# Making the joined product of queries and keys two groups ahead, at the last step of a group

### What does this kernel compute?

```python
def _L1_attn_ref(x, W_qkv, W_o):                 # x: (4, 512, 256), normalised
    qkv = jnp.einsum('bsd,de->bse', x, W_qkv)
    q, k, v = jnp.split(qkv, 3, axis=-1)
    q, k, v = (to_heads(q), to_heads(k), to_heads(v))          # 16 heads of 16
    attn = jnp.einsum('bhqd,bhkd->bhqk', q, k) / math.sqrt(HEAD_DIM)
    attn = attn + alibi_bias(seq_len, N_HEADS)[None] + causal_mask(seq_len)[None, None]
    attn = jax.nn.softmax(attn, axis=-1)
    y = jnp.einsum('bhqk,bhkd->bhqd', attn, v)
    y = y.transpose(0, 2, 1, 3).reshape(bsz, seq_len, n_embd)
    return jnp.einsum('bsd,de->bse', y, W_o)
...
x = x + _L1_attn_ref(_layernorm(x, axis=-1), L1_attn_W_qkv, L1_attn_W_o)
x = x + _L1_ffn_ref(_layernorm(x, axis=-1), L1_ffn_Wg, L1_ffn_w1, L1_ffn_w2)   # router, top 2 of 8, two matrices
```

### What was edited?

The product is made at the end of a group's last step, and for the group after next; the first two products are made ahead of all steps. The splitting follows on ScalarE and VectorE. Side work moves up to two steps earlier, mostly one, since the bank is taken at the last step. The two weight loads are issued after the moves of the second group.

```diff
-        def steps(step, side):
+        def steps(step, side, late):
             for n in range(0, UNITS, 2):
                 G, at = n // GU, n % GU // 2
                 step(n, G, at)
                 if G >= NG:
                     side(G // NG - 1, (G % NG, at))
+                late(G, at)
...
 # sync: the loads of w1 and w2 leave the start, and stand behind the moves of group 1
+                    if G == 1:
+                        sp.dma_start(w1[:, :, :], ins["w1"][0]...).then_inc(first_loaded, 16)
+                        sp.dma_start(w2[:, :, :], ins["w2"][0]...).then_inc(first_loaded, 16)
...
 # gpsimd
                 copy_low(0)
+                copy_low(1)
...
-                    if G + 1 < GROUPS:
+                    if 2 <= G + 1 < GROUPS:
                         copy_low(G + 1)
...
 # tensor
-                    if at == 0 and G + 1 < GROUPS:
-                        ...
-                        queries_keys(G + 1)
...
-                    if at == 4 and G >= NG:
+                    if at == 3 and G >= NG:
                         pe.wait_ge(normed, G)
+                def late(G, at):
+                    if at == 7 and G + 2 < GROUPS:
+                        b, g = G // NG - 1, G % NG
+                        pe.wait_ge(normed, G)
+                        if b >= 0 and g == 0:
+                            pe.wait_ge(x_added, 2 * b + 2)
+                        if b >= 0 and g == 1:
+                            pe.wait_ge(logit_out, b + 1)
+                        if b >= 0 and g == 2:
+                            pe.wait_ge(before_out, b + 1)
+                        queries_keys(G + 2)
...
                 queries_keys(0)
+                pe.wait_ge(low_out, 1)
+                queries_keys(1)
                 scores(0)
-                steps(step, side)
+                steps(step, side, late)
...
 # scalar (vector alike, with lows for highs)
-                    if at == 0 and G + 1 < GROUPS:
-                        highs(G + 1)
+                def late(G, at):
+                    if at == 7 and G + 2 < GROUPS:
+                        highs(G + 2)
```

More of the change, by code:

```diff
@@ L1484, in _ @@
                 sp.dma_start(w_g[:, :, :], ins["w_g"].rearrange("(c p) k -> p c k", p=P)).then_inc(gate_loaded, 16)
-                sp.dma_start(w1[:, :, :], ins["w1"][0].rearrange("(c p) f -> p c f", p=P)).then_inc(first_loaded, 16)
-                sp.dma_start(w2[:, :, :], ins["w2"][0].rearrange("(c p) d -> p c d", p=P)).then_inc(first_loaded, 16)
                 outv = out.rearrange("b (t p) d -> p (b t) d", p=P)
@@ L1495, in _ @@
                         sp.dma_start(half_slot(high, G, j, 1), half_slot(high, G, j, 0)).then_inc(queries_moved, 16)
+                    if G == 1:
+                        sp.dma_start(w1[:, :, :], ins["w1"][0].rearrange("(c p) f -> p c f", p=P)).then_inc(first_loaded, 16)
+                        sp.dma_start(w2[:, :, :], ins["w2"][0].rearrange("(c p) d -> p c d", p=P)).then_inc(first_loaded, 16)
                     if G % NG == 2 and G > NG:
@@ L1704, in step @@
                         turn_back(G - 1)
-                    if at == 4 and G >= NG:
+                    if at == 3 and G >= NG:
                         pe.wait_ge(normed, G)
+                def late(G, at):
[9 more added lines that the diff above has]
+                        queries_keys(G + 2)
                 def side(b, at):
+                    if at == (0, 3):
+                        turn_y(b, 0, ps_qk)
                     if at == (0, 4):
-                        turn_y(b, 0, ps_qk)
+                        turn_y(b, 1, ps_qk)
                     if at == (0, 5):
-                        turn_y(b, 1, ps_qk)
+                        project(b, 0, ps_qk)
                     if at == (0, 6):
-                        project(b, 0, ps_qk)
-                    if at == (0, 7):
                         project(b, 1, ps_qk)
+                    if at == (1, 3):
+                        turn_x(b, 0, ps_qk)
                     if at == (1, 4):
-                        turn_x(b, 0, ps_qk)
+                        turn_x(b, 1, ps_qk)
                     if at == (1, 5):
-                        turn_x(b, 1, ps_qk)
-                    if at == (1, 6):
                         route(b, ps_qk)
-                    if at == (2, 4):
+                    if at == (2, 3):
                         count(b, ps_qk)
                 queries_keys(0)
+                pe.wait_ge(low_out, 1)
+                queries_keys(1)
                 scores(0)
-                steps(step, side)
+                steps(step, side, late)
                 mixes(UNITS // HG - 1)
@@ L1802, in side @@
                 def side(b, at):
+                    if at == (0, 3):
+                        copy_y(b, 0, ps_qk)
                     if at == (0, 4):
-                        copy_y(b, 0, ps_qk)
-                    if at == (0, 5):
                         copy_y(b, 1, ps_qk)
-                    if at == (1, 2):
+                    if at == (1, 1):
                         root(b)
+                    if at == (1, 3):
+                        copy_x(b, 0, ps_qk)
                     if at == (1, 4):
-                        copy_x(b, 0, ps_qk)
-                    if at == (1, 5):
                         copy_x(b, 1, ps_qk)
-                    if at == (2, 0):
+                    if at == (1, 7):
                         exps_of_gates(b)
+                def late(G, at):
+                    if at == 7 and G + 2 < GROUPS:
+                        highs(G + 2)
                 act.wait_ge(row_scaled, 1)
                 highs(0)
+                highs(1)
                 exps(0)
                 exps(1)
-                steps(step, side)
+                steps(step, side, late)
                 copy_mixes(GROUPS - 1)
@@ L1981, in step, with late @@
                         norms(G - 1)
-                    if at == 0 and G + 1 < GROUPS:
-                        lows(G + 1)
                 def side(b, at):
+                    if at == (0, 5):
+                        add(b, 0, ps_qk)
                     if at == (0, 6):
-                        add(b, 0, ps_qk)
-                    if at == (0, 7):
                         add(b, 1, ps_qk)
-                    if at == (1, 1):
+                    if at == (1, 0):
                         statistics(b)
-                    if at == (1, 3):
+                    if at == (1, 2):
                         normalise(b)
+                    if at == (1, 5):
+                        take_logits(b, ps_qk)
                     if at == (1, 6):
-                        take_logits(b, ps_qk)
-                    if at == (1, 7):
                         highest(b)
+                    if at == (2, 0):
+                        number(b)
                     if at == (2, 1):
-                        number(b)
+                        code(b)
                     if at == (2, 2):
-                        code(b)
+                        gates(b)
                     if at == (2, 3):
-                        gates(b)
+                        place(b, ps_qk)
                     if at == (2, 4):
-                        place(b, ps_qk)
-                    if at == (2, 5):
                         slots(b)
+                def late(G, at):
+                    if at == 7 and G + 2 < GROUPS:
+                        lows(G + 2)
                 dve.tensor_scalar(row_scale[:, :], lo_rows[:, :], 1.0 - scale, scale, ALU.mult, ALU.add).then_inc(row_scaled, 1)
@@ L2012, in _ @@
                 for h in range(H1):
-                    if h == HG:
-                        lows(0)
+                    if h in (HG, 2 * HG):
+                        lows(h // HG - 1)
                     dve.tensor_scalar(biases[:, h, :], distance[:, :], float(slopes[h]), None, ALU.mult).then_inc(biased, 1)
```

### Where does the old version spend its time?

The page is one execution under the profiler, slowest core; times in us unless marked ns, Lnnn a source line. Parts: engine busy times, 40 slices in busy tenths (PEclk is TensorE's granted clock), DMA queues, the critical chain, the costliest instruction groups (busy, mean ns, idle before and its releaser), DMA issues. The chain is left out here.

```text
span 1917.5 us, 31445 instructions
## 1 busy us (share of the span) xinstructions
PE 1736.9 (91%) x11414; PEld 1448.1 (76%) x11414; DVE 1103.0 (58%) x2724; ACT 881.3 (46%) x1852; POOL 744.5 (39%) x628
## 2 busy tenths in 40 slices
PE   6799999999999799999999999958888885699997
PEld 4678788788888678888888888845556564698987
DVE  3777667777777654444444444456676674354443
ACT  3667666766767332323233333216776563122221
POOL 2445544644555343434344444331120202155454
PEclk9899999999999799999999999988988787799999
DMA  5200000000000142322222221110011111333332
GB/s 157 105 1 2 1 1 2 2 1 2 1 2 1 55 110 79 86 87 86 87 86 86 85 87 62 45 50 15 16 49 26 36 28 49 113 101 95 93 94 22
DMA packets 91744, 100.84 MB, mean 53 GB/s; under 512 B 19775, under 2 KB 68288, under 8 KB 91592
## 3 DMA queue, kind: packets, MB, share of 16 engines
q1 hardware_dynamic: 77252, 86.94, 14.8%
q0 software_dynamic: 7296, 8.47, 2.2%
q10 hardware_dynamic: 7044, 3.43, 0.7%
HBM read 77.91 MB, written 17.47 MB: 50 GB/s over the span
## 5 line engine op out<-in xcount | busy, mean ns | idle before, releaser
L318 POOL TENSOR_TENSOR l_probs<-l_probs,l_inverses 128x512 f32<-128x512 f32 x256 | 260.8, 1040 | 297.0 <-DVE l_inverses L793 297.0
L1211 POOL TENSOR_TENSOR e_scaled<-e_gate,e_weight 128x512 f32<-128x512 f32 x132 | 170.7, 1294 | 344.6 <-ACT e_gate L1142 339.7
L1311 DVE TENSOR_TENSOR e_hidden<-psum,e_scaled 128x512 f32<-128x512 f32 x132 | 91.2, 691 | 318.3 <-POOL e_scaled L1211 318.1
L1142 ACT ACTIVATE e_gate<-psum 128x512 f32<-128x512 f32 x132 | 78.9, 598 | 401.7 <-PE psum L1023 401.6
L780 DVE TENSOR_REDUCE l_neg_max<-psum 128x2 f32<-128x1024 f32 x128 | 156.3, 1222 | 83.5 <-PE psum L478 83.0
L648 ACT CAST l_probsT_hi<-psum 128x512 fp32r<-128x512 f32 x256 | 139.4, 596 | 78.6 <-PE psum L486 78.4
L639 ACT ACTIVATE l_probs<-psum,l_neg_max 128x512 f32<-128x512 f32 x256 | 175.1, 698 | 0.6 <-DVE l_neg_max L780 0.6
L786 DVE TENSOR_TENSOR l_probsT_lo<-psum,l_probsT_hi 128x512 fp32r<-128x512 f32 x256 | 163.7, 674 | 12.1 <-ACT l_probsT_hi L648 12.0
L1023 PE MATMUL psum<-e_xT_hi,e_w_hi 128*128 128x512 f32 x528 | 166.4, 397 | 1.9 <-DVE e_hidden L1311 1.9
L1023 PE MATMUL psum<-e_xT_lo,e_w_hi 128*128 128x512 f32 x528 | 167.8, 399 | 0.0
L1023 PE MATMUL psum<-e_xT_hi,e_w_lo 128*128 128x512 f32 x528 | 166.1, 395 | 0.0
(11 more groups left out here) (289 smaller groups left out, 4180.7 us busy)
## 6 DMA issues: line engine op xcount, KB each, us to landing
e_weight<-comb_dram SPq DMA_DIRECT2D x264, 128.0 KB, 2.9
w<-in_w SPq DMA_DIRECT2D x16, 1024.0 KB, 5.7
e_w_raw<-in_w_gu SPq DMA_DIRECT2D x33, 256.0 KB, 3.3
dispatched_dram<-l_UT SPq DMA_DIRECT2D x8, 650.0 KB, 6.3
rows<-dispatched_dram SPq DMA_DIRECT2D x8, 650.0 KB, 7.9
e_w_raw<-in_w_d SPq DMA_DIRECT2D x33, 128.0 KB, 3.4
x<-in_hidden SPq DMA_DIRECT2D x4, 512.0 KB, 5.0
l_w_o<-in_w_o ACTq DMA_DIRECT2D x1, 2048.0 KB, 14.2
```

The costliest lines, as they stand in the source:

```text
L318: pool.tensor_tensor(probs[:, q, :], probs[:, q, :], inverses[:, k % 4, i:i + 1].to_broadcast([P, S]), ALU.mult).then_inc(scaled, 1)
L1211: pool.tensor_tensor(scaled[:, u, :], gate[:, u, :], weight[:, n % 4, :], ALU.mult).then_inc(scaled_done, 1)
```

### How fast was the old version?

| What | Value |
| --- | --- |
| time, median of 3 runs | 1910.89 us (1908.95 to 1914.72) |
| the profiled execution, its own time | 1919.26 us |
| span of the profiled execution | 1917.5 us |
| PE busy | 1736.9 us (91%) |
| DVE busy | 1103.0 us (58%) |
| ACT busy | 881.3 us (46%) |
| POOL busy | 744.5 us (39%) |
| first scores of the stage | at 1293.0 us |
| last scores of the stage | at 1593.6 us |

### Faster or slower?

Run time went down by 0.83%.

The changed kernel takes 1896.28 us (median of 5 runs, 1895.06 to 1901.89) against 1909.16 us before (5 runs); the ratio is 0.9917, 95% interval 0.9895 to 0.9938. The profiled execution took 1895.57 us, its span is 1893.8 us.

A forecast was written before the change was run, and what follows sets the result against it. VectorE was taken to set the pace in routed attention. Savings of 17 us at the low half and about 12 us at moved queries, two thirds of 29 kept, gave 19 us: 1892 us, range 1877 to 1908.

The forecast's parts named there:

- VectorE sets the pace, and where it idles the time is lost: Routed attention's 256 units: VectorE was taken as the limiting engine, losing time in two idle holes at each group boundary.
- The hole before the low half shrinks from 2.1 to 1.2 us, worth 17 us: Group boundary: VectorE's wait for product and ScalarE's high half shrinks, in 14 places instead of 15; 34.5 to 17 us.
- The moves get a whole group of slack, so the second hole is gone: about 12 us: Group boundary: moved queries no longer delay the next group's first scores, as moves gain a group of slack; about 12 us.
- the second hole: Group boundary: next group's first scores wait for moved queries, TensorE 0.69 us, VectorE 1.47 us at one; 11.8 us can go.
- the two windows: TensorE's waits for moved queries over the stage: 17.1 us, of which 12.4 at the start stays, and 7.1 us.
- I keep about two thirds, 19 us: Whole change: the two savings, 29 us, do not fully add, as TensorE's next transposes stand behind the product; 19 us kept.
- The later loads: The weight loads issued later than before; the prediction gave them no term.
- The way to slower: ScalarE waits for the product ahead of next exponentials, 14 waits each 0.8 us longer, weights late once: 1923 us; slower 0.10.

### Why the time fell, and which steps of the prediction held

A stretch, below, is the time from the first scores of one group to those of the next; the first batch's groups have no side work.

**The main cause** is that the moves of queries and keys land before the first scores of a group want them. With the product left in its new place and the moves held back to about their old point, the kernel took 1915.06 us (10 runs, 1899.74 to 1923.6) against 1914.92 for the kernel before, measured alongside (ratio 0.9987, interval 0.9957 to 1.0016), where the unheld change had a ratio of 0.9917. With the product left in the first step but made two groups ahead in three buffers, and GpSimd's copy of the low half behind its row sends as in the changed kernel, the ratio was 0.9919. The first takes the early moves away and the gain goes; the second has the early moves without the new place, and the gain is all there. The first is not pure, as the hold also lengthened the hole ahead of VectorE's low half (21.6 to 27.5 us in all); the second does not depend on it.

In time this shows in two ways. At the full granted clock a wait costs its own length: with the moves held, two stretches of the first batch took 16.4 and 17.3 us, 14.7 plus their waits of 1.69 and 2.52. Beside that, TensorE's granted clock in the stage rose from 0.87 to 0.92, and its busy time fell from 259.3 to 244.0 us for the same matmuls. How much of the higher clock comes from the missing waits is not shown, since it also fell, to 0.85, in a stretch of the changed kernel that had no such wait.

**"VectorE sets the pace, and where it idles the time is lost"** is not what the rows show. In the changed kernel's first-batch stretches of 14.7 us VectorE is busy for 11.7, ScalarE for 12.6 and TensorE for 13.3 us, so VectorE has the most room of the three; over the whole stage it is busy 210 of 286 us and TensorE 244. VectorE's work in the stage is unchanged and its idle time fell, but not every hole counts, as the next point shows.

**"The hole before the low half shrinks from 2.1 to 1.2 us, worth 17 us"** is the step that failed. The size was right at a boundary of the first batch, 1.14 us; in all it fell from 34.5 to 21.6 us, by 12.9 and not 17. The worth was not. In the kernel that had the early moves alone, with the copy behind the sends, the hole stayed at 35.0 us, and it was as fast as the changed one (ratios 0.9919 and 0.9917). With the copy ahead of the sends in both, the kernel with the shorter hole took 1885.78 us and the other 1891.02, with intervals that overlap. So by the medians the place, with all that moved for it, is worth 0 to about 5 us, not 17. In the first batch the shorter hole bought 0.4 us a group (14.7 against 15.1 us), because VectorE met a new wait behind it: 0.37 us for transposes that now stand behind the product, while a wait of 0.39 us for the next scores became 0.49. In the groups with side work nothing of it was to be seen: 202.9 us with the shorter hole against 202.7 without.

**"The moves get a whole group of slack, so the second hole is gone: about 12 us"** failed as well, in mechanism and in size, and the two errors pulled in opposite directions. The product made at a group's end for the group after next is only one step earlier than before. At a boundary of the first batch the moves, which need 7.6 us, began 8.4 us ahead of the scores. That is just enough where nothing else holds them. Where GpSimd's copy stands behind eight row sends it is not: there TensorE had waited 2.32 and 2.88 us before, and now waited 3.37 and 4.00. So the change took away the 5.4 us of waiting in the first four stretches, which fell by 10.5 us, and left the other eleven with 7.4 us of waiting instead of 7.1; they fell by 2.6 us. With that copy put ahead of the sends the changed kernel took 1885.78 us (ratio 0.9876), about 8 us less by the ratios, so part of the expected gain was lost there. With all waits after the start gone, by three buffers and the product two groups ahead in the first step, the ratio was 0.9895, about 20 us: the second hole was worth more than the 12 us given to it.

Two readings behind that step were off. TensorE's waits after the start were 12.5 us and not 11.8, as the two windows added up leave out the 0.69 us at 1364.10. And VectorE's hole of 1.47 us there was not all waiting for moves, since 0.70 us of it is there without a wait too.

**"I keep about two thirds, 19 us"**: the medians differ by 12.9 us and the ratio makes it 15.8. That the total came out near was luck: a hole priced at 17 us that was worth 0 to 5 stood beside one priced too low.

**The later loads**, given no term: with the loads back at the start the kernel took 1899.66 us (ratio 0.9941, interval 0.9918 to 0.9964), which is not told apart from the change. **The way to slower**, ScalarE standing 0.8 us longer for each product ahead of its exponentials, did not come about: from first to last scores it stood 28.8 us for its products before and 20.3 after, and the first batch's stretches of 14.7 us are below every one there before.

That side work moved up in its steps does not explain the small gain in its groups: with the second group's work back in its old steps the kernel took 1898.97 us (ratio 0.9939). The waits that stayed do explain it: without them the eleven stretches with side work take 202.9 us instead of 215.0. How the 18.4 us that each of these then still takes, against 14.7 in the first batch, divides between work, other waits and a granted clock of 0.86 to 1.00 stays open.

### What carries over to other kernels?

A wait shows when a transfer is late, not how much slack a change gives it: count the steps between the old and the new place of the producer, and set the lead that results (here 8.4 us) beside what the transfer needs (7.6 us). Follow the chain to the transfer through every in-order queue, since a short copy behind long sends is as late as the sends. Before an engine's hole is priced, compare the engines' busy times in the stretch itself. A hole is worth only what is left when the next wait behind it is met; leaving it in place and changing only the other thing prices it.

### What did the runs show of the hardware?

In the kernel before, a round of four small moves takes 3.8 us from its issue to the next one's start (1356.52 to 1360.31), although each move lands in 1.9 us (median): the four issues alone take 2.4 us on SyncE's queue.

A wait of TensorE cost its own length while the granted clock stayed at 1.00 (17.3 us for a stretch with a wait of 2.52 us, 14.7 without). It can cost more when the clock falls behind it. After that same wait, in the run with the moves held, the next joined product took 3.33 us instead of 1.98, and the stretch that followed had a granted clock of 0.91, so part of it ran at the lower level, 1.2 of 2.4 GHz; without such waits the same stretches have 1.00. The Trainium skill, "TensorE: Matmul & The Clock Gate", section "HAM oscillation — how this bites in real kernels", tells of a kernel whose waits for DMA let the clock drop, so that the matmuls behind each wait run slow. The trace agrees in kind at this wait, with 3.33 against 1.98 us for the same four matmuls; behind the wait of 1.69 us in the same run they took 1.98. Such waits are not the only occasion: a stretch with side work in the changed kernel (1362.75 to 1385.94) had 0.85 with no wait of TensorE above 1.0 us.

Eight indirect row sends occupied GpSimd's queue for 10.2 us (1403.27 to 1413.45), 1.0 to 1.2 us each with 0.3 between, and held a copy of 0.6 us that another engine's work depended on.
